# Second attention of a two-layer block: float32 probabilities stream past stationary values in four column quadrants, queries and keys of two heads in 64-row halves

**Profile.** The page is one execution under the profiler, slowest core; times in us unless marked ns, Lnnn a source line. Parts: engine busy times, 40 slices in busy tenths (PEclk is TensorE's granted clock), DMA queues, the critical chain, the costliest instruction groups (busy, mean ns, idle before and its releaser), DMA issues.

```text
span 268.8 us, 4795 instructions
## 1 busy us (share of the span) xinstructions
PE 220.3 (82%) x1778; PEld 172.3 (64%) x1778; DVE 155.6 (58%) x403; ACT 153.3 (57%) x272; POOL 104.6 (39%) x99
## 2 busy tenths in 40 slices
PE   2796889999999999999996564498979956976825
PEld 2375658888886887888885333376757834864715
DVE  0977956333353252213558979089698789568240
ACT  2268266755464445655430286579679867997102
POOL 1600113000270059780000139559796767366020
PEclk9999997999999999999999588555555965595577
DMA  7897333321014551081000002800000000000000
GB/s 189 296 298 213 96 85 94 98 67 33 15 61 110 76 81 29 21 142 16 2 0 0 7 2 84 97 9 2 0 7 2 21 1 7 4 20 2 0 21 20
DMA packets 13285, 15.64 MB, mean 58 GB/s; under 512 B 850, under 2 KB 8512, under 8 KB 13264
## 3 DMA queue, kind: packets, MB, share of 16 engines
q1 hardware_dynamic: 13264, 15.36, 24.2%
HBM read 9.72 MB, written 2.20 MB: 44 GB/s over the span
## 4 chain that ended last, share of the span: by engine, by line
PE 58%; DVE 18%; issue 8%; DMA 5%; ACT 5%; POOL 5%; SPq 1%; POOLq 0%; DVEq 0%; ACTq 0%
PE bank L504 21%; PE bank L493 5%; PE bank L495 5%; PE bank L494 5%; PE bank L561 5%; DVE xn L933 4%; PE bank L652 4%; PE bank L712 3%; DVE nm L1094 2%; DMA w_raw<-q_scr 2%; DMA x_sb<-in_x 2%; DVE st L922 2%; POOL rstd L310 2%; POOL area L383 2%; ACT area L874 2%
## 5 line engine op out<-in xcount | busy, mean ns | idle before, releaser
L803 ACT ACTIVATE area<-bank,cols,sc 128x512 f32<-128x512 f32 x64 | 49.5, 776 | 43.8 <-PE bank L495 43.5
L504 PEld LDWEIGHTS bank<-w_raw,area 128*128 128x128 f32 x512 | 67.9, 194 | 9.0 <-issue 0.3
L504 PE MATMUL bank<-w_raw,area 128*128 128x128 f32 (+1 forms) x512 | 68.5, 277 | 0.0
L383 POOL TENSOR_TENSOR area<-area 128x512 f16<-128x512 f32 x47 | 55.6, 1202 | 32.5 <-ACT area L874 32.4
L1094 DVE TENSOR_REDUCE nm<-bank 128x2 f32<-128x512 f32 x64 | 42.1, 684 | 26.2 <-PE bank L561 25.9
L871 ACT ACTIVATE area<-bank 128x512 f32<-128x512 f32 x64 | 39.1, 611 | 13.8 <-PE bank L652 11.3
L310 POOL TENSOR_TENSOR rstd<-vps,minus_half 128x4 f32<-128x4 f32 (+1 forms) x10 | 9.6, 958 | 82.6 <-DVE vps L927 82.5
L874 ACT ACTIVATE area<-bank 128x512 f16<-128x512 f32 x64 | 39.2, 613 | 0.0
L1074 DVE SCALAR_TENSOR_TENSOR acc<-bank,lg,acc 128x128 f32<-128x128 f32 x56 | 15.7, 343 | 38.5 <-PE bank L504 33.5
L561 PE MATMUL bank<-k_st,w_raw 96*128 96x256 bf16 x128 | 30.1, 335 | 9.5 <-DVE nm L1094 6.0
L652 PE MATMUL bank<-w_raw,k_st 102*128 102x256 bf16 x128 | 34.7, 367 | 3.2 <-ACT area L874 2.9
(11 more groups left out here) (182 smaller groups left out, 297.1 us busy)
## 6 DMA issues: line engine op xcount, KB each, us to landing
k_st<-part SPq DMA_DIRECT2D x1, 3264.0 KB
w_raw<-in_L_ffn_W SPq DMA_DIRECT2D x1, 2048.0 KB, 9.0
k_st<-k_scr SPq DMA_DIRECT2D x12, 128.0 KB
w_raw<-q_scr SPq DMA_DIRECT2D x12, 128.0 KB, 4.6
k_scr<-part SPq DMA_DIRECT2D x1, 768.0 KB, 3.3
q_scr<-part SPq DMA_DIRECT2D x2, 384.0 KB, 2.9
ctx_sb<-in_ctx SPq DMA_DIRECT2D x1, 512.0 KB, 4.1
x_sb<-in_x SPq DMA_DIRECT2D x1, 512.0 KB, 5.4
```

The costliest lines, as they stand in the source:

```text
L383: nc.gpsimd.tensor_tensor(pT_lo[:, m % 6, :], pT[:, m % 4, :], pT_hi[:, m % 6, :], ALU.subtract).then_inc(g_plo, 1)
L504: ins = mm(bank[:, 4 + par, t * P:(t + 1) * P], hid[:, par, c, t * P:(t + 1) * P], w, start=(c == 0 and t == 0), stop=(c == FC - 1 and t = ...
L803: fn(hid[:, par, c, :], bank[:, c, :], ACT.Gelu, scale=col(DESC), bias=cols[:, bass.ds(R_B1 + e * FC + c, 1)]).then_inc(a_gelu, 1)
```

**Old kernel.**

| | before |
|---|---|
| median of 3 runs | 270.69 us (270.23 to 270.95) |
| profiled execution | 270.81 us, span 268.8 us |
| mean granted TensorE clock | 0.835 |
| busy: TensorE matmul / weight load | 220.3 / 172.3 us |
| busy: VectorE / ScalarE / GpSimd | 155.6 / 153.3 / 104.6 us |
| exponentials of the second attention (L871) | first at 155.2 us, last at 246.5 us |
| DMA | 15.64 MB, mean 58 GB/s |

**Reference program.**

```python
x = x + L0_xattn(layernorm(x), ctx, ctx)      # one head of 128, causal
x = x + L0_ffn(layernorm(x))                  # 8 experts of 128 -> 512 -> 128, top 2 gates
x = x + L1_xattn(layernorm(x), ctx, ctx)      # below
x = x + L1_ffn(layernorm(x))                  # weights rounded to -1, 0, 1; relu

def L1_xattn(query, key, value, Wq, bq, Wk, bk, Wv, bv, Wo, bo):
    B, S, D = query.shape; H, Dk = 16, 8
    q = (query @ Wq + bq).reshape(B, S, H, Dk).transpose(0, 2, 1, 3)
    k = (key @ Wk + bk).reshape(B, S, H, Dk).transpose(0, 2, 1, 3)
    v = (value @ Wv + bv).reshape(B, S, H, Dk).transpose(0, 2, 1, 3)
    scores = jnp.einsum('bhqd,bhkd->bhqk', q, k) / jnp.sqrt(jnp.float32(Dk))
    attn = jax.nn.softmax(scores, axis=-1)
    out = jnp.einsum('bhqk,bhkd->bhqd', attn, v).transpose(0, 2, 1, 3).reshape(B, S, D)
    return out @ Wo + bo
```

**Modification.** The split of the probabilities goes away: ScalarE makes one exponential per head, in float32, into a ring of 12. The values are the stationary operand, 32 columns per head (8 values, a column of ones for the sum of the softmax, zeros), and four heads stand in the four column quadrants of the array; the probabilities stream past them, 256 columns of float32 for each head and half of the keys. The outcome stands transposed in PSUM, so it is copied to SBUF (oT; one half by VectorE, one by ScalarE), transposed back by TensorE and divided. Queries and keys are laid out anew: the two heads of a slot are head g on rows 0 to 63 and head g + 8 on rows 64 to 127 of the array, 48 rows each (51 with the maxima), and no keys of zeros are needed. To get the queries so, the columns of Wq and its bias are permuted on GpSimd. GpSimd also takes the split of the last feed forward's input and the whole split of the queries, and VectorE the rounding of the last feed forward's weights. The scores for the maxima of the first batch begin one expert earlier and end within the experts, the second half of the queries is computed before the slots, and the slots' order is written out anew.

```diff
-    KROWS = TERMS * 2 * DK
-    KFULL = KROWS + 6
-    QPART = [0, 0, 0, 1, 1, 2]
-    KPART = [0, 1, 2, 0, 1, 0]
+    KROWS = TERMS * DK
+    KFULL = KROWS + 3
+    KPART = [0, 0, 0, 1, 1, 2]
+    SPLIT = ((0, 3), (3, 2), (5, 1))
     HG = NH // 2
-    VW = 2 * DK + 1
+    VP = 32
+    PER = P // VP
     NSELF = 3
     PV_BANK = (6, 3)
-
-
-
-    FIRST, AHEAD = NG + 3, NG + NG // 2
-    LAG = 2
-    SLOTS = range(B * NG + NG + 3)
+    NP = 12
...
+    for n, units in ((0, (10, 11)), (1, (12, 13)), (2, (14, 15)), (10, (16,)), (11, (17, 18)), (12, (19,)), (13, (20, 21)), (14, (22, 23)),
+                     (15, (24, 25)), (16, (26,)), (17, (27, 28)), (18, (29,)), (19, (30, 31))):
+        BESIDE[n] = list(units)
+
+    PARTS_AT = {3: 1, 15: 2, 20: 3}
...
-        v1 = sb("v1", [P, NT, NH, DK])
-
-        v_parts = sb("v_parts", [P, NT, NH, VW], F16)
+        v_ext = sb("v_ext", [P, NT, NH, VP])
...
+            def write_queries(h):
+                sp.wait_ge(g_qpart, h + 1)
                 for j in range(2):
-                    at = 2 * DK * t + DK * j
-                    src = k_scr[:, KPART[t], :].rearrange("(g j r) n -> j r g n", j=2, r=DK)[j]
-                    dst = k_st[at:at + DK, :, :].rearrange("r (g j) n -> r j g n", j=2)[:, j]
-                    sp.dma_start(dst, src).then_inc(d_kr, 16)
+                    sp.dma_start(q_scr[h, j].rearrange("i p n -> p i n"),
+                                 part[HG * DK * j:HG * DK * (j + 1), :, h * HN:(h + 1) * HN]).then_inc(d_qw[h], 16)
 
             def load_queries(h):
-                sp.wait_ge(g_qpart, h + 1)
-                sp.dma_start(q_scr[h], part[:, :, h * HN:(h + 1) * HN]).then_inc(d_qw[h], 16)
-                sp.wait_ge(d_qw[h], 16)
-                for t in range(TERMS):
-                    src = q_scr[h, :, QPART[t], :].rearrange("(g r) n -> r g n", r=2 * DK)
-                    sp.dma_start(q_st[2 * DK * t:2 * DK * (t + 1), :, h * HN:(h + 1) * HN], src).then_inc(d_qr[h], 16)
-
-            load_queries(0)
-            for b in range(B):
+                sp.wait_ge(d_qw[h], 32)
+                for j in range(2):
+                    for first, n in SPLIT:
+                        at = HG * DK * j + DK * first
+                        sp.dma_start(q_st[at:at + DK * n, :, h * HN:(h + 1) * HN],
+                                     q_scr[h, j, 0:n].rearrange("i (r g) n -> (i r) g n", g=NG)).then_inc(d_qr[h], 16)
+
+            def write_maxima(b):
                 sp.wait_ge(a_nm, b + 1)
                 sp.dma_start(m_scr[b], nmT[:]).then_inc(d_mw[b], 16)
+
+            def load_maxima(b):
                 sp.wait_ge(d_mw[b], 16)
-                sp.dma_start(q_st[KROWS:KFULL, :, b * S:(b + 1) * S],
-                             m_scr[b].rearrange("(g r) n -> r g n", r=6)).then_inc(d_mr[b], 16)
-                if b == 0:
-                    load_queries(1)
-                if b >= 2:
-                    store(b - 2)
+                for j in range(2):
+                    sp.dma_start(q_st[HG * DK * j + KROWS:HG * DK * j + KFULL, :, b * S:(b + 1) * S],
+                                 m_scr[b].rearrange("(j g r) n -> j r g n", j=2, r=3)[j]).then_inc(d_mr[b], 16)
+
+            write_queries(0)
+            load_queries(0)
+            write_maxima(0)
+            load_maxima(0)
+            write_maxima(1)
+            write_queries(1)
+            load_maxima(1)
+            load_queries(1)
+            for b in range(2, B):
+                write_maxima(b)
+                load_maxima(b)
+                store(b - 2)
             store(B - 2)
             store(B - 1)
             sp.wait_ge(d_out, 16 * B)
...
+            def query_parts(h):
                 c = slice(h * HN, (h + 1) * HN)
-                pool.wait_ge(a_qpart, 2 * h + 1 + i)
-                if i == 0:
-                    nc.gpsimd.tensor_tensor(k32[:, c], k32[:, c], part[:, 0, c], ALU.subtract).then_inc(g_qrest, 1)
-                else:
-                    pool.wait_ge(g_qrest, h + 1)
-                    nc.gpsimd.tensor_tensor(part[:, 2, c], k32[:, c], part[:, 1, c], ALU.subtract).then_inc(g_qpart, 1)
+                pool.wait_ge(v_q1, h + 1)
+                own(nc.gpsimd.tensor_copy(part[:, 0, c], k32[:, c]))
+                own(nc.gpsimd.tensor_tensor(k32[:, c], k32[:, c], part[:, 0, c], ALU.subtract))
+                own(nc.gpsimd.tensor_copy(part[:, 1, c], k32[:, c]))
+                nc.gpsimd.tensor_tensor(part[:, 2, c], k32[:, c], part[:, 1, c], ALU.subtract).then_inc(g_qpart, 1)
...
             def score(w):
-                u, qt = divmod(w, QT)
+                u, j = divmod(w, 2)
                 b, g = divmod(u, NG)
                 if w == 0:
                     pe.wait_ge(d_kr, 16 * 2 * TERMS)
                     pe.wait_ge(a_fwT, 2)
-                if w == QT * NG:
-                    pe.wait_ge(a_gelu, 2 * E * FC)
-                if g == 0 and qt == 0 and b % 2 == 0:
-                    pe.wait_ge(d_qr[b // 2], 16 * TERMS)
-                old = w - (2 if w < QT * NG else 3)
-                if old >= 0:
-                    pe.wait_ge(v_max, old + 1)
-                q = q_st[0:KROWS, g, b * S + qt * P:b * S + (qt + 1) * P]
-                for j in range(2):
-                    ins = mm(bank[:, score_bank(w), j * S:(j + 1) * S], q, k_st[0:KROWS, 2 * g + j, b * S:(b + 1) * S],
-                             start=True, stop=True)
+                if w in (2 * NG, 2 * NG + 1):
+                    pe.wait_ge(v_o2, w - 1)
+                elif w >= 2:
+                    pe.wait_ge(v_max, w - 1)
+                if g == j == 0 and b % 2 == 0:
+                    pe.wait_ge(d_qr[b // 2], 16 * 2 * len(SPLIT))
+                rows = slice(HG * DK * j, HG * DK * j + KROWS)
+                for qt in range(QT):
+                    ins = mm(bank[:, score_bank(w), qt * S:(qt + 1) * S], q_st[rows, g, b * S + qt * P:b * S + (qt + 1) * P],
+                             k_st[rows, g, b * S:(b + 1) * S], start=True, stop=True)
                 ins.then_inc(p_s1, 1)
...
             def scores_T(n, j):
                 b, g = divmod(n, NG)
                 if g == j == 0:
-                    pe.wait_ge(d_mr[b], 16)
+                    pe.wait_ge(d_mr[b], 32)
                 m = 2 * n + j
                 if m == 0:
                     pe.wait_ge(d_kone, 32)
-                    pe.wait_ge(v_o2, 2 * E)
-                if m >= 2:
-                    pe.wait_ge(a_phi, m - 1)
+                if m < 3:
+                    pe.wait_ge(a_gelu, 2 * E * FC - (FC - 1) + m)
+                else:
+                    pe.wait_ge(a_exp, m - 2)
+                rows = slice(HG * DK * j, HG * DK * j + KFULL)
                 for kt in range(QT):
-                    k = k_st[0:KFULL, 2 * g + j, b * S + kt * P:b * S + (kt + 1) * P]
-                    ins = mm(bank[:, 4 + j, kt * S:(kt + 1) * S], k, q_st[0:KFULL, g, b * S:(b + 1) * S], start=True, stop=True)
+                    ins = mm(bank[:, m % 3, kt * S:(kt + 1) * S], k_st[rows, g, b * S + kt * P:b * S + (kt + 1) * P],
+                             q_st[rows, g, b * S:(b + 1) * S], start=True, stop=True)
                 ins.then_inc(p_s2, 1)
 
-            def values(n, j):
-                b, g = divmod(n, NG)
-                head, m = 2 * g + j, 2 * n + j
-                group, hd = divmod(head, HG)
-                if m == 0:
-                    pe.wait_ge(g_vpart, 1)
-                    pe.wait_ge(a_x3T, 2)
-                if b and hd == 0:
-                    pe.wait_ge(v_o1, 2 * b - 1) if group == 0 else pe.wait_ge(v_x3, b)
-                if vector_splits(n, j):
-                    pe.wait_ge(v_plo, low_done(n, j, True))
-                else:
-                    pe.wait_ge(g_plo, low_done(n, j, False))
+            def values(k):
+                b, group = divmod(k, FC)
+                half, pair = divmod(group, 2)
+                if k == 0:
+                    pe.wait_ge(v_v1, 2)
+                    pe.wait_ge(v_max, 2 * NG)
+                if k == 2:
+                    pe.wait_ge(a_gelu, 2 * E * FC)
+                if b and pair == 0:
+                    pe.wait_ge(v_o1, 2 * b - 1) if half == 0 else pe.wait_ge(v_x3, b)
+                pe.wait_ge(a_exp, PER * (k + 1))
+                for kt in range(QT):
+                    for i in range(PER):
+                        m = PER * k + i
+                        head = NG * (i % 2) + 2 * group + i // 2
+                        ins = mm(bank[VP * i:VP * (i + 1), PV_BANK[half], pair * S:(pair + 1) * S], v_ext[:, QT * b + kt, head, :],
+                                 pT[:, prob_slot(m), kt * S:(kt + 1) * S], start=(kt == 0), stop=(kt == QT - 1))
+                ins.then_inc(p_pv, 1)
+
+            def outputs_T(b, half):
+                pe.wait_ge(v_oT, b + 1) if half == 0 else pe.wait_ge(a_oT, b + 1)
                 for qt in range(QT):
```

(156 more changed lines are left out.)

260 lines of the change are left out of this document (124 added, 136 removed).

**Effect.** The kernel now needs 2.4% more time.

| | before | after |
|---|---|---|
| median | 270.82 us (270.23 to 272.40) | 277.71 us (276.40 to 278.58) |
| ratio after / before | | 1.024, 95% interval 1.018 to 1.030 |
| profiled span | 268.8 us | 276.2 us |
| last accumulation of the experts starts | 145.2 us | 158.7 us |
| first exponential of the second attention | 155.2 us | 168.1 us |

The change made the kernel 2.4% slower; 248 us was forecast. Some executions of a kernel run in a slower state of the chip, and ratios leave them out; where half or more of the runs went out so, the median of all runs stands beside the ratio.

What follows compares the result with a forecast made beforehand. TensorE at half clock, broken by waits on its helpers, was taken as the bound. From 270.7 us: slots save 21, start 2, tail costs 3, about 250; clock gives 2 more: 248 us, range 237 to 262.

Steps and rivals of the forecast that it cites:

- 2 more for the clock: Whole kernel: a clock that is high part of the time should give 2 us more, taking about 250 us to 248.
- the tail: After the slots: one copy, four transposes and a GpSimd split longer, about 3 us by estimate.
- The forecast's own way to a slower kernel: Value matmuls in the slots: quadrants run one after another, some 3.6 us a slot, about 293 us; chance of slower 0.08.
- The slots can start about 2 us earlier: Start of the slots: first-batch maxima are ready within the experts, so the slots begin about 2 us earlier.
- this overlap as a small gain: Score pairs in the slots: the pairs in row halves may overlap a little; no size given.
- 32 slots at 2.1 us are 67 us: Second attention's slots: at TensorE's half-clock need, nothing else waited for, they take 67 us instead of 91, 24 saved.
- the sum kept 3 us for those that stay: Waits in the slots: of 24 us saved, 21 were kept in the forecast, to allow for waits that stay.

**Why the prediction was wrong.**

**Main cause.** The change does shorten the part that it is about, but only by 5.5 us, and it delays everything ahead of it by 13.5 us. The largest single piece of that delay, 4.6 us, has nothing to do with attention: GpSimd's writing of the new value tile and its split of the keys fell onto the first feed forward's gates, seven small VectorE operations, which went from 1.6 us to 10.3 us. With only that GpSimd work moved elsewhere the ratio to the kernel before was 0.9995 (0.994 to 1.005) instead of 1.024 (1.018 to 1.030), and the median of all ten runs was 273.3 us beside 271.8: the slowdown is gone or nearly so.

**Where the forecast missed.** 248 us were forecast and 277.7 measured, 29.7 us more. The start of the slots (forecast 2 us earlier, measured 12.9 later) makes 14.9 us of it. The slots (forecast 21 us shorter, and 2 more for the clock; measured 4.7 shorter) make 18.3 us, and the tail gives 3.8 us back. So two steps failed, the start and the slots. The forecast's own way to a slower kernel, quadrants one after another, did not happen; the kernel became slower by a way that the forecast did not have.

**"The slots can start about 2 us earlier" failed.** They started 12.9 us later (168.1 instead of 155.2 us), because the experts ended 13.5 us later. The traces divide that into 1.6 us by which the gates started later, after TensorE's clock had risen later (runs of kernels with the same start differ by as much, so this may be no part of the change), 4.6 us of the collision of GpSimd with the gates, and 7.2 us in the second half of the experts. The prediction named what GpSimd loses and a split in the tail; it put the new preparation ahead of the slots at nothing and did not ask beside what it would run. Nor did it ask what the removed zeros of the keys had kept apart. In the kernel before, GpSimd waited 26.7 us for the transfer that writes them, and so the key split stood at 72 us, clear of the gates; without the wait it ran at 50.6 us.

The Trainium skill states, in "SBUF — State Buffer", section "Who interferes with whom", that VectorE and GpSimd share a port pair that one instruction holds to its end, that VectorE operations with two SBUF inputs meet only GpSimd operations that read, and that a scalar operation or a copy meets any of them where it runs in a mode with two ports. By that rule, the trace agrees: a two-input VectorE operation on 8 elements took 1.00 us beside a cast, a one-input scalar operation took 3.45 us beside a memset, and a reciprocal beside a memset still 0.20 us.

**The scores of the first batch inside the experts were taken as free.** They were not, in two ways. Begun one expert earlier, the first of them waited 2.4 us for the queries, and behind that wait the granted clock stood at half for about 3 us. With only these scores begun two chunks (half an expert) later, the ratio was 1.013 instead of 1.024, 3 us less. And each switch of TensorE between the full array and a 64-row half cost 0.10 us at full clock, 0.2 us for a score by itself, 3.2 us for sixteen. Issued in pairs, an expert with four scores took 7.02 us instead of 7.86: half of that from fewer switches, half because the two row halves ran side by side. The prediction had this overlap as a small gain and never had the switch. In the Trainium skill, "TensorEngine Tiling (Array Packing)", section "Key Properties" says that changing the tiling mode drains TensorE and that tiles work in parallel; the trace agrees with both, with 0.10 us for the first, and for the second four matmuls in 0.33 us, the switch back with it, where two on one half took 0.32.

**"32 slots at 2.1 us are 67 us" failed.** They took 86.6 us from first to last exponential. The quadrants, on which the forecast's rival hung, were right: eight float32 value matmuls of four heads took 1.00 us at full clock and 1.86 at half, while one after another they would have taken about 4.4 us at full clock (16 x 0.277). The two exponentials became one, as forecast, at 0.60 us. The size was wrong for two reasons. The first is the price of a slot: 91 us is an average with everything in it, 2.1 us was read from a stretch of 5 us with only scores and values. Per batch TensorE also transposes, projects and runs the last feed forward: 22 us in the slots as the sum of their groups' busy time (6.3 us the new transposes back, 9.3 the last feed forward, 2.6 the projection, 3.9 other transposes). The second is the waits: the sum kept 3 us for those that stay, and TensorE sat idle 14.7 us of the 86.6, above all before score pairs (8.6 us, 7.6 of them for VectorE) and before transposed scores (4.3). It was busy for the other 71.9 us, at a mean granted clock of 0.70 in the slots; in the kernel before it was busy 68.6 of 91.3 us, at 0.65. So the change took waits away and no work from TensorE. The value products even cost it more: 0.18 us a head in the chain before and 0.47 now (1.86 for four), both at half clock.

**The order of the slots cost more.** The second half of the queries was ready at 172.1 us, but the queue first waited for other maxima, and it left at 180.2; then sixteen units of maxima (two pairs of scores each, of which VectorE takes the maxima) stood in ten slots, where TensorE and VectorE took turns. By the starts of the exponentials these ten took 42.3 us (192.3 to 234.6), 4.2 us a slot, against 1.8 us in the last eleven. With the load ahead and one unit to a slot the ratio was 0.993 (0.988 to 0.998; median of all ten runs 272.7 us beside 271.8), and the slots took 81.3 us, where four runs with the old order had 86.5 to 89.6. TensorE's waits for VectorE fell from 7.6 to 2.9 us, and its waits for transfers rose from 3.8 to 6.8. Which of the two edits did more was not tried.

**The tail** was forecast 3 us longer and came out 0.8 us shorter (21.5 instead of 22.3 us from the last exponential): 3 was an estimate by parts for a tail with one copy, four transposes and a split more. That estimate is not refuted by itself, since the two tails ran at different clocks: the granted clock was full when the tail began (1.00 at 250 to 255 us), where it had been half before (0.50 at 245 to 250 us).

**The direction.** With GpSimd's work away from the gates, the first batch's scores begun later and issued in pairs, and the slots in the other order, the same attention ran at 258.6 us, a ratio of 0.949 (0.941 to 0.956). So this form can be faster, as the forecast said of it; where its parts stood in the program made it slower. The slots still took 83.3 us, TensorE idle in 16.1 of them, so the forecast of 67 was not reached even so.

**What stays open.** The query wait and the collision do not add up simply: with GpSimd's work moved and the scores begun later 271.5 us were measured (263.7 to 273.1), hardly less than with GpSimd's work moved alone, while all four edits together gained nearly their sum. Whether the value tile's zeros or the split of the keys did more of the collision was not tried. Where the clock stood low differed from run to run by enough to hide 2 us.

**What to carry to other kernels.**

Work that moves to an idle engine still has a neighbour: look up in the timeline what stands beside it, above all short serial chains of VectorE beside long GpSimd instructions, and ask what a wait that you remove had kept apart. Price a stage by all that runs in it, batch steps too, before you subtract an average from a best stretch. Small matmuls in another array mode want to be issued together, so that a change of mode is paid once.

**What the runs showed of the hardware.**

- A VectorE operation on 8 elements took 3.45 us, 20 times its 0.17, beside a GpSimd memset of 3.51 us; five of the seven gate operations lasted until the GpSimd instruction beside them ended.
- Four float32 column quadrants run side by side: 1.00 us for eight matmuls of 256 columns at full clock, 1.86 us at half.
- A switch between the full array and a 64-row half cost 0.10 us at full clock, where the weight load started with its matmul and not 0.11 us ahead of it; four matmuls on two row halves took 0.33 us where two on one took 0.32, each with the switch back.
